# Two small operations of a layer norm's statistics, made by GpSimd instead of VectorE

## The chip, the cores and the metric

The kernel runs on one core of one Trainium2 chip. The metric is the device time of one execution in microseconds (us); three runs of the kernel before the change took 2557.42, 2558.41 and 2559.56 us, and their median, 2558.41 us, is the time before.

## The reference

Sixty-four images of 12 channels are summed over 16x16 patches, mixed to 192 features and joined with 128 text tokens to 324 tokens a sequence. Two blocks follow, each on a layer-normalised copy of the running sum `h`. Cut to what matters here:

```python
def _layernorm(x, axis=-1, eps=1e-05):
    m = jnp.mean(x, axis=axis, keepdims=True)
    v = jnp.var(x, axis=axis, keepdims=True)
    return (x - m) / jnp.sqrt(v + eps)
...
h = _L0_tok_ref(x, L0_tok_channel_weights)      # pooled patches times channel weights
h = jnp.concatenate([h, txt], axis=1)
h = h + _L0_attn_ref(_layernorm(h, axis=-1), ...)   # normalises once more, projection, causal conv, silu, gated scan
h = h + _L0_ffn_ref(_layernorm(h, axis=-1), ...)    # shared feed-forward + top-2 of 8 experts
```

The first block begins with a layer norm of its own, so the kernel folds two norms in a row into one: the variance is scaled by `1 + EPS` and `EPS*EPS` is added before the power of -1/2. Before the feed-forward block the norm is plain: factor 1, offset `EPS`.

## The kernel before, in words

The 64 sequences are worked off in 32 pairs. A sequence is three tiles of 108 tokens (`TM`), one token per partition, 192 features along the free axis. Everything is software-pipelined: each engine has an order written out by hand (`PE_ORDER`, `ACT_ORDER`, `DVE_ORDER`, `POOL_ORDER`, `SP_ORDER`, lines 22 to 70), in which `stats:1@2` means "step `stats` of sequence 1 of the pair that is two pairs ahead". One iteration of all five orders finishes one pair and starts another. The engines follow their orders strictly, and only semaphores tie them together.

What is queued on the engines around the changed operations:

- **VectorE (DVE)** pools image chunks (`pool`, line 1105), multiplies and splits operands for TensorE (`hid`, `mixAlo`, `dClo` and others, lines 1310 and 1127), runs the conv taps (L1134) and the scan, does the routing (`rt`, `rankd`, `weigh`: lines 1211 to 1265, with the weights of the gates in L1239 to L1249) and the statistics. The steps `stats` (of `h`, before the first block) and `statsf` (of `hf`, before the feed-forward) come four times in an iteration: both sequences of a pair in each. Each calls `stats_of` (L1113): three `bn_stats` (L1115), a one-element memset behind a semaphore (L1111), three `bn_aggr` (L1119) into `mv` (mean and variance per token), then, after a wait on its own `bn_aggr`, two operations of 108x3 elements: L1122, `rstd <- mv`'s variance times a slope plus an offset, and L1123, `negm <- -mean`. The last one releases GpSimd.
- **GpSimd (POOL)** has `rstd` and `rstdf` (`rstd_of`, L734): the power -1/2 (L736, in place in `rstd`), and after a wait for it `shift = negm * rstd` (L738), which releases ScalarE. Its other work: `addy` (L745 and L746: `h += y` from `yz`, and a copy to `zs`), `scanin` (L752, L753), and indirect DMAs, whose descriptors it writes itself: `scat` scatters six groups of normalised rows to their experts (L759), `tscat` stores table entries (L766), and `badd` adds four groups of expert results to the output (L779). Its order in an iteration:

```python
POOL_ORDER = (
    "addy:1:0@-1 addy:1:1@-1 badd:2@-6 rstd:1@0 scanin@-1 tscat@-2 scat:1@-2 rstdf:0@-1 rstdf:1@-1 "
    "badd:0@-5 addy:0:0@0 badd:1@-5 addy:0:1@0 rstd:0@1 scat:0@-1 "
)
```

- **ScalarE (ACT)** applies `rstd` and `shift` to the tiles (`norm`, `normf`, L898), evacuates PSUM and computes silu, exp and tanh.
- **TensorE (PE)** transposes the normalised tiles (L1544) and runs all products (L1522).

`scat:0` waits for `weigh:0` on VectorE (`s_row`, set by L1249). In VectorE's order `weigh:1` stands after `rankd:1`, which waits for a product of TensorE.

Of the kernel before, what the change touches and what calls it, by code (L numbers as in the profile page):

```python
# [10 lines left out]
ALU = mybir.AluOpType  # L11
# [102 lines left out]
def build(nc, x, txt, cw, ln_g, ln_b, W_in, b_in, W_conv, b_conv, W_xp, b_xp, W_dt, b_dt, W_us, b_us,  # L114
# [7 lines left out]
    TM = L // 3  # L122
# [9 lines left out]
    EPS = 1e-5  # L132
# [19 lines left out]
    with ctx:  # L152
        def sb(name, shape, dt=F32):
            return ctx.enter_context(nc.sbuf_tensor(name, shape, dt))

        def sem(name):
            return ctx.enter_context(nc.semaphore(name))
# [35 lines left out]
        h = sb("h", [P, 2, 2, 3, D])  # L193
        hf = sb("hf", [P, 2, 2, 3, D])
        res = sb("res", [P, 2, 3, D])
        stats = sb("stats", [P, 4, 3, 6])
        mv = sb("mv", [P, 4, 3, 2])
        rstd = sb("rstd", [P, 4, 3])
        negm = sb("negm", [P, 4, 3])
# [111 lines left out]
        s_job = {k: sem(f"{k}_product") for k in ("poolp", "mixA", "mixC", "in", "act", "dtds", "us", "mlpA", "mlpC",  # L311
                                                  "route", "rank", "tab", "bTA", "bTC")}
        s_tokens = sem("tokens_in_h")
        s_stat, s_mv, s_var, s_rstd_c, s_rstd, s_norm = (sem(n) for n in (
            "stats_chain", "mean_var", "variance_scaled", "rstd_chain", "rstd_and_shift", "normalised"))
        s_statf, s_mvf, s_varf, s_rstdf_c, s_rstdf, s_normf = (sem(n) for n in (
            "mlp_stats_chain", "mlp_mean_var", "mlp_variance_scaled", "mlp_rstd_chain", "mlp_rstd_and_shift", "mlp_normalised"))
        s_mixAhi, s_mixAlo, s_mixChi, s_mixClo = (sem(n) for n in ("mixA_hi", "mixA_lo", "mixC_hi", "mixC_lo"))
        s_mlpAhi, s_mlpAlo, s_mlpChi, s_mlpClo = (sem(n) for n in ("mlpA_hi", "mlpA_lo", "mlpC_hi", "mlpC_lo"))
        s_xin, s_tap, s_acted, s_yz, s_hy = (sem(n) for n in ("conv_input", "conv_taps", "conv_silu", "yz_evacuated", "h_plus_y"))  # L320
# [33 lines left out]
        def wait(eng, s, value):  # L354
            if isinstance(value, int) and value <= 0:
                return
            eng.wait_ge(s, value)
# [14 lines left out]
        def exists(name, q):  # L372
            return q.within(0, NG - 1) if name in BLOCK_OPS else q.within(0, NP - 1)
# [292 lines left out]
        def _(pool):  # L666
# [64 lines left out]
            pool.wait_ge(s_const, 2)  # L731
            pool.memset(begun_at[:, :], 0.0).then_inc(s_tick, 1000)

            def rstd_of(q, b, k, ready, chain_sem, done):  # L734
                wait(pool, ready, q.at(2, b + 1))
                pool.tensor_tensor(rstd[0:TM, k, :], rstd[0:TM, k, :], power[0:TM, :], ALU.pow).then_inc(chain_sem, 1)  # L736
                wait(pool, chain_sem, q.at(2, b + 1))
                pool.tensor_tensor(shift[0:TM, k, :], negm[0:TM, k, :], rstd[0:TM, k, :], ALU.mult).then_inc(done, 1)  # L738

            def add_y(q, b, k):  # L740
                wait(pool, s_yz, q.at(4, 2 * b + k + 1))
                m = slice(0, 2) if k == 0 else slice(2, 3)
                if (b, k) == (0, 0):
                    wait(pool, s_job["dtds"], q.at(1))
                pool.tensor_tensor(h[0:TM, q.z, b, m, :], h[0:TM, q.z, b, m, :], yz[0:TM, b, m, 0:D], ALU.add)  # L745
                pool.tensor_copy(zs[0:TM, :, m, NST * b:NST * (b + 1)],  # L746
                                 yz[0:TM, b, m, D:NX].rearrange("p m (k n) -> p k m n", k=2)).then_inc(s_hy, 1)

            def scan_inputs(q):
                wait(pool, s_exp2, q.at(1, 1))  # L750
                wait(pool, s_sp, q.at(4, 3))
                pool.tensor_tensor(sc[5][:, :], sc[6][:, :], sc[6][:, :], ALU.mult)  # L752
                pool.tensor_tensor(sc[2][:, :], sc[2][:, :], sc[6][:, :], ALU.mult).then_inc(s_ab, 1)  # L753

            def scatter(q, b):
                wait_first(pool, (s_pos, q.at(2, b + 1)), (s_row, q.at(2, b + 1)))
                for r in range(2):
                    for m in range(3):
                        pool.indirect_dma_start(xs[:, :], bass.IndirectOffsetOnAxis(ap=pos[0:TM, q.z, b, 3 * r + m:3 * r + m + 1], axis=0),  # L759
                                                xnf[0:TM, q.z, b, m, :], None).then_inc(s_scat[q.z][b], 16)  # L760
# [21 lines left out]
            def iteration(i):  # L782
                for name, b, k, off in POOL_STEPS:
                    q = i.plus(off)
                    if not exists(name, q):
                        continue
                    if name == "rstd":
                        rstd_of(q, b, b, s_var, s_rstd_c, s_rstd)
                    elif name == "rstdf":
                        rstd_of(q, b, 2 + b, s_varf, s_rstdf_c, s_rstdf)  # L790
                    elif name == "addy":
                        add_y(q, b, k)
                    elif name == "scanin":
                        scan_inputs(q)
                    elif name == "scat":
                        scatter(q, b)
                    elif name == "tscat":
                        store_table(q)
                        if q.m is None and q.c == NP - 1:
                            store_parts()  # L800
                    elif name == "badd":
                        add_block(q, b)
                    else:
                        raise AssertionError(name)
# [3 lines left out]
            for t in range(TAIL_BLOCKS):  # L808
# [3 lines left out]
                j, n = Index(None, NG + t // 3), t % 3  # L812
# [274 lines left out]
        def _(dve):  # L1087
# [21 lines left out]
            def settle(s, value):  # L1109
                wait(dve, s, value)  # L1110
                dve.memset(settled[:, :], 0.0)  # L1111

            def stats_of(q, b, k, src, chain_sem, aggregated, done, slope, offset):  # L1113
                for m in range(3):
                    ins = dve.bn_stats(stats[0:TM, k, m, :], src[0:TM, m, :])  # L1115
                ins.then_inc(chain_sem, 1)
                settle(chain_sem, q.at(2, b + 1))
                for m in range(3):
                    ins = dve.bn_aggr(mv[0:TM, k, m, :], stats[0:TM, k, m, :])  # L1119
                ins.then_inc(aggregated, 1)  # L1120
                wait(dve, aggregated, q.at(2, b + 1))
                dve.tensor_scalar(rstd[0:TM, k, :], mv[0:TM, k, :, 1], slope, offset, ALU.mult, ALU.add)  # L1122
                dve.tensor_scalar(negm[0:TM, k, :], mv[0:TM, k, :, 0], -1.0, None, ALU.mult).then_inc(done, 1)  # L1123

            def split_lo(dst, src, hi, hi_ready, value, done):
                wait(dve, hi_ready, value)
# [227 lines left out]
            def step(name, b, k, q):  # L1354
                if name == "stats":
                    wait(dve, s_tokens, q.at(2, b + 1))
                    wait(dve, s_txt[q.z][b], q.half(32, 32))
                    stats_of(q, b, b, h[:, q.z, b], s_stat, s_mv, s_var, 1.0 + EPS, EPS * EPS)
                elif name == "statsf":
                    wait(dve, s_hf, q.at(4, 2 * b + 2))  # L1360
                    stats_of(q, b, 2 + b, hf[:, q.z, b], s_statf, s_mvf, s_varf, 1.0, EPS)
                elif name == "mixAlo":
                    split_lo(mixA_lo[:, :], bank("mixA", b)[:, 0:L], mixA_hi[:, :], s_mixAhi, q.at(2, b + 1), s_mixAlo)
                elif name == "mixClo":
# [106 lines left out]
            for part, rr in ((0, P), (1, R)):  # L1471
                chain(dve.memset(uslT[part][:, :, :], 0.0))
                for b in range(2):
                    for m in range(3):
                        at = 32 * m + NST * b
                        dve.tensor_copy(uslT[part][:, 3 * b + m, at:at + NST], acc[0:rr, 0, NST * part:NST * (part + 1)])
                        ins = dve.tensor_tensor(uslT[part][:, 3 * b + m, 96:97], col[0:rr, USC + part:USC + part + 1],
                                                col[0:rr, XPC + part:XPC + part + 1], ALU.add)
# [4 lines left out]
            for part, w in ((0, routeA), (1, routeC)):  # L1483
                chain(dve.tensor_copy(w[:, 0:16], rt_st[:, part, :]))
                ins = dve.tensor_tensor(w[:, 16:32], rt_st[:, part, :], w[:, 0:16].bitcast(F32), ALU.subtract)
# [331 lines left out]
```

## Time and profile before

| | |
|---|---|
| median of three runs | 2558.41 us (2557.42 to 2559.56) |
| the profiled execution, its own time | 2549.66 us |
| its span, first to last instruction | 2547.9 us |
| TensorE busy | 2329.7 us, 91% |
| VectorE busy | 2179.1 us, 86%, 7357 instructions |
| ScalarE busy | 1389.6 us, 55% |
| GpSimd busy | 1407.7 us, 55%, 1474 instructions |
| VectorE `rstd<-mv` (L1122) and `negm<-mv` (L1123) | 128 each, 21.7 and 20.6 us |
| GpSimd power (L736) | 128, 142.9 us |
| GpSimd `shift` (L738) | 128, 38.7 us |

A busy time is the sum of the durations of an engine's instructions, and the share is of the span. Small instructions overlap their neighbours (the next one starts before the last one's end), so the step from one start to the next says more than a duration. TensorE's ends are modelled. The chain of waits is followed back from the last instruction; with a window it shows which engine set the pace there.

### The profile page before, as it was taken

The numbers are of one execution on the slowest core, as the hardware profiler recorded it, in microseconds if no ns is written. First come the engines' busy times: TensorE is split into PE (matmuls) and PEld (weight loads), VectorE is DVE, ScalarE is ACT, GpSimd is POOL, SyncE is SP. The second block draws the span as 40 slices with busy tenths as digits, with TensorE's granted clock in tenths as the row PEclk, the third lists the DMA queues.
The fourth block names the chain that finished last, engine by engine and source line by source line (L and its number), as shares of the span: only waits on it lengthen the run. The fifth ranks groups of instructions, "written<-read, shape, count | busy, mean of one in ns | idle before, by whom it ended". The sixth has DMA issues, their size and how long they took to land.

```text
span 2547.9 us, 51309 instructions
## 1 busy us (share of the span) xinstructions
PE 2329.7 (91%) x15666; PEld 2197.1 (86%) x15666; DVE 2179.1 (86%) x7357; ACT 1389.6 (55%) x3371; POOL 1407.7 (55%) x1474
## 2 busy tenths in 40 slices
PE   3488899999999999999999999999999999998673
PEld 2378889999999999999999999999999999997663
DVE  4688999999999999999999999999999999874331
ACT  0455456556656556565556566556665566653432
POOL 2133336555555656665555556566665555666555
PEclk9689999999999999999999999999999999998886
DMA  5455556666666666666666666666666665456661
GB/s 170 145 174 180 166 178 167 177 176 171 168 183 170 171 179 173 179 172 180 176 173 167 177 185 161 176 178 175 176 177 176 176 171 157 96 130 177 170 161 42
DMA packets 348429, 423.82 MB, mean 166 GB/s; under 512 B 59267, under 2 KB 312516, under 8 KB 334716
## 3 DMA queue, kind: packets, MB, share of 16 engines
q1 hardware_dynamic: 256242, 353.63, 43.5%
q0 software_dynamic: 86048, 64.96, 16.4%
q10 hardware_dynamic: 5866, 1.95, 0.4%
q8 instruction: 127, 2.08, 0.3%
q14 instruction: 146, 1.20, 0.1%
HBM read 329.47 MB, written 95.78 MB: 167 GB/s over the span
## 4 chain that ended last, share of the span: by engine, by line
PE 45%; DVE 31%; issue 9%; DMA 6%; POOL 4%; ACT 2%; SPq 1%; ACTq 1%; DVEq 0%; POOLq 0%
PE gu L1522 16%; PE misc L1522 13%; PE acc L1522 12%; DVE pooled L1105 5%; DMA out_dram<-y,idx 4%; DVE conv L1134 3%; DVE hid L1310 3%; DVE res L1316 2%; POOL out_dram L816 2%; PE misc L1544 2%; DMA ring<-in_x_dram 2%; POOL out_dram L779 2%; PE misc L1624 2%; DVE gsc L1239 1%; DVE stats L1115 1%
## 5 line engine op out<-in xcount | busy, mean ns | idle before, releaser
L779 POOL DMA_INDIRECT out_dram<-y,idx x360 | 586.2, 1628 | 181.0 <-issue 107.5
L759 POOL DMA_INDIRECT expert_rows<-xnf,pos x384 | 385.7, 1004 | 175.0 <-issue 114.1
L1522 PE MATMUL acc<-dnw,hid 128*108 128x192 f32 x2304 | 440.7, 330 | 0.0
L1105 DVE TENSOR_REDUCE pooled<-ring 128x28 f32<-128x448 f32 x672 | 396.4, 610 | 45.3 <-DMA ring<-in_x_dram 44.0
L736 POOL TENSOR_TENSOR rstd<-rstd,power 108x3 f32<-108x3 f32 x128 | 142.9, 1116 | 524.4 <-DVE negm L1123 524.4
L1522 PEld LDWEIGHTS acc<-dnw,hid 128*108 128x108 f32 x2304 | 366.9, 174 | 6.1
L1134 DVE SCALAR_TENSOR_TENSOR conv<-xin,taps,conv 128x324 f32<-128x324 f32 x576 | 323.2, 562 | 15.7
L1522 PE MATMUL gu<-mlpA_hi,upA_hi 128*128 128x324 f32 x768 | 284.7, 371 | 0.2
L1522 PE MATMUL misc<-actw,conv 128*108 128x224 f32 x1152 | 243.3, 357 | 8.0 <-ACT conv L913 6.5
L1522 PE MATMUL gu<-mlpC,upC_lo 128*128 128x324 f32 x768 | 240.1, 313 | 0.0
L1522 PE MATMUL gu<-mlpA_hi,upA_lo 128*128 128x324 f32 x768 | 239.3, 312 | 0.0
L1522 PE MATMUL gu<-mlpA_lo,upA_hi 128*128 128x324 f32 x768 | 239.2, 311 | 0.0
L1522 PE MATMUL gu<-mlpC,upC_hi 128*128 128x324 f32 x768 | 239.1, 311 | 0.0
L1522 PE MATMUL gu<-xA_hi,wb 128*128 128x432 f32 x624 | 206.7, 413 | 18.0 <-DMA wb<-expert_weights 13.2
L959 ACT ACTIVATE hid<-gu 128x324 f32<-128x324 f32 x384 | 168.1, 438 | 96.8 <-PE acc L1522 68.5
L1522 PEld LDWEIGHTS misc<-actw,conv 128*108 128x108 f32 x1152 | 197.3, 176 | 25.1 <-issue 5.1
L745 POOL TENSOR_TENSOR h<-h,yz 108x384 f32<-108x384 f32 (+1 forms) x128 | 119.8, 936 | 157.2 <-ACT yz L919 148.4
L1310 DVE TENSOR_TENSOR hid<-gu,hid 128x324 f32<-128x324 f32 x384 | 188.6, 492 | 12.3 <-PE gu L1522 5.3
L987 ACT ACTIVATE y<-acc,gk 108x192 f32<-108x192 f32 x416 | 140.5, 423 | 99.7 <-DMA out_dram<-y,idx 86.3
L1522 PE MATMUL acc<-wb,dA_hi 128*108 128x192 f32 x832 | 158.7, 274 | 38.5 <-ACT y L987 34.3
L1522 PE MATMUL gu<-xC,wb 128*128 128x432 f32 x624 | 176.1, 364 | 0.0
L1522 PEld LDWEIGHTS acc<-wb,dA_hi 128*108 128x108 f32 x832 | 122.3, 186 | 48.4 <-issue 48.1
(304 smaller groups left out, 6254.7 us busy)
## 6 DMA issues: line engine op xcount, KB each, us to landing
ring<-in_x_dram SPq DMA_DIRECT2D x1344, 112.0 KB
wb<-expert_weights SPq DMA_DIRECT2D x104, 1152.0 KB, 6.4
rows<-expert_rows SPq DMA_DIRECT2D x93, 330.8 KB
out_dram<-res SPq DMA_DIRECT2D x64, 243.0 KB
out_dram<-y,idx POOLq DMA_INDIRECT x416
expert_weights<-wb SPq DMA_DIRECT2D x8, 768.0 KB, 8.3
expert_rows<-xnf,pos POOLq DMA_INDIRECT x384
h<-in_txt_dram SPq DMA_DIRECT2D x64, 81.0 KB
```

Of the source, the lines that this page charges most:

```text
L736: pool.tensor_tensor(rstd[0:TM, k, :], rstd[0:TM, k, :], power[0:TM, :], ALU.pow).then_inc(chain_sem, 1)
L745: pool.tensor_tensor(h[0:TM, q.z, b, m, :], h[0:TM, q.z, b, m, :], yz[0:TM, b, m, 0:D], ALU.add)
L759: pool.indirect_dma_start(xs[:, :], bass.IndirectOffsetOnAxis(ap=pos[0:TM, q.z, b, 3 * r + m:3 * r + m + 1], axis=0), xnf[0:TM, q.z, b, m, ...
L779: pool.indirect_dma_start(out_rows, bass.IndirectOffsetOnAxis(ap=idx[0:TM, j.z, n, t:t + 1], axis=0), y[0:TM, p, t, :], None, compute_op=A ...
L816: pool.indirect_dma_start(out_rows, bass.IndirectOffsetOnAxis(ap=idx[0:TM, j.z, n, k:k + 1], axis=0), y[0:TM, (j.z + n) % 2, k, :], None, ...
L959: act.activation(hid[:, u % 3, :], gu[:, 2 * slot_no("gate", u), 0:L], ACT.Silu).then_inc(s_sil, 1)
L987: ins = act.activation(y[0:TM, p, t, :], acc[0:TM, t // 2, D * (t % 2):D * (t % 2 + 1)], ACT.Copy, scale=gk[0:TM, p, 1, t:t + 1])
L1105: dve.tensor_reduce(pooled[:, tile, 2 * G * j:2 * G * (j + 1)], ring[:, c % RING, :].rearrange("p (t k) -> p t k", k=PATCH), AX_X, ALU.add ...
L1134: dve.scalar_tensor_tensor(conv[:, b, e, :], xin[:, e, 2 - j:2 - j + L], taps[:, e, 2 - j:3 - j], conv[:, b, e, :], ALU.mult, ALU.add).the ...
L1310: dve.tensor_tensor(hid[:, u % 3, :], gu[:, 2 * slot_no("gate", u) + 1, 0:L], hid[:, u % 3, :], ALU.mult).then_inc(s_hid, 1)
L1316: ins = dve.scalar_tensor_tensor(res[0:TM, b, m, :], acc[0:TM, m // 2, D * (m % 2):D * (m % 2 + 1)], alpha[0:TM, q.z, b, m:m + 1], hf[0:TM ...
L1522: return nc.tensor.matmul(dst, w, m, start=start, stop=stop)
```

## The change

Both operations move from VectorE's `stats_of` into GpSimd's `rstd_of`. VectorE's last `bn_aggr` now releases GpSimd. GpSimd makes `negm`, then `rstd`, waits for them, takes the power, waits, and makes `shift`. The semaphore on which VectorE waited for its own `bn_aggr` is gone; GpSimd's chain semaphore counts two instead of one.

```diff
-            def rstd_of(q, b, k, ready, chain_sem, done):
+            def rstd_of(q, b, k, ready, chain_sem, done, slope, offset):
                 wait(pool, ready, q.at(2, b + 1))
+                pool.tensor_scalar(negm[0:TM, k, :], mv[0:TM, k, :, 0], -1.0, None, ALU.mult)
+                pool.tensor_scalar(rstd[0:TM, k, :], mv[0:TM, k, :, 1], slope, offset, ALU.mult, ALU.add).then_inc(chain_sem, 1)
+                wait(pool, chain_sem, q.at(4, 2 * b + 1))
                 pool.tensor_tensor(rstd[0:TM, k, :], rstd[0:TM, k, :], power[0:TM, :], ALU.pow).then_inc(chain_sem, 1)
-                wait(pool, chain_sem, q.at(2, b + 1))
+                wait(pool, chain_sem, q.at(4, 2 * b + 2))
                 pool.tensor_tensor(shift[0:TM, k, :], negm[0:TM, k, :], rstd[0:TM, k, :], ALU.mult).then_inc(done, 1)
...
-            def stats_of(q, b, k, src, chain_sem, aggregated, done, slope, offset):
+            def stats_of(q, b, k, src, chain_sem, done):
...
                 for m in range(3):
                     ins = dve.bn_aggr(mv[0:TM, k, m, :], stats[0:TM, k, m, :])
-                ins.then_inc(aggregated, 1)
-                wait(dve, aggregated, q.at(2, b + 1))
-                dve.tensor_scalar(rstd[0:TM, k, :], mv[0:TM, k, :, 1], slope, offset, ALU.mult, ALU.add)
-                dve.tensor_scalar(negm[0:TM, k, :], mv[0:TM, k, :, 0], -1.0, None, ALU.mult).then_inc(done, 1)
+                ins.then_inc(done, 1)
```

The callers pass the slopes and offsets to `rstd_of` in place of `stats_of`. Nothing else changes.

## Rows read from the trace of the kernel before

**Rows 1.** Busy time by engine, 420 to 2094 us; count, clock, DMA share, GB/s.
```profile
420.00:2094.00 1674.00, 1652.48 (x11438) 1571.15 (x11438) 1584.32 (x5394) 1001.20 (x2447) 1006.84 (x1031) 1.00 0.65 175
```
**Rows 2.** Chain of waits, 1080 to 1152 us: start, length, what.
```profile
1080.38 0.58 PE misc L1522 x2
...
1124.14 0.18 DVE rb L1255
...
1126.22 1.58 DVE gsc L1239
...
1149.56 0.60 DVE xC L1127
```
**Rows 3.** TensorE's waits, 427 to 2094 us: total us, times, longest.
```profile
PE misc L1522 <- DVE us L1195: 7.2, 24, 0.4
PE misc L1522 <- DVE xC L1127: 6.8, 24, 0.3
...
PE acc L1522 <- DVE res L1316: 2.2, 13, 0.2
```
**Rows 4.** Timeline of VectorE through one `stats:1`: start, length, instruction.
```profile
1134.65 0.21 DVE L1119 BATCH_NORM_AGGREGATE mv<-stats 108x2 f32<-108x6 f32 x2
1134.90 0.17 DVE L1122 TENSOR_SCALAR rstd<-mv 108x3 f32<-108x3 f32 x1
1134.98 0.16 DVE L1123 TENSOR_SCALAR negm<-mv 108x3 f32<-108x3 f32 x1
1135.05 0.20 DVE L1291 SCALAR_TENSOR_TENSOR c<-misc,c 16x1 f32<-16x1 f32 x1
```
**Rows 5.** Timeline of GpSimd in the set-up, a small TENSOR_SCALAR.
```profile
10.31 0.18 POOL L708 TENSOR_SCALAR c<-c 16x1 f32<-16x1 f32 x1
```
**Rows 6.** Timeline of GpSimd, one iteration: `rstdf:0`, `rstd:0`, `scat:0`, `addy:1`.
```profile
1084.37 0.88 POOL L736 TENSOR_TENSOR rstd<-rstd,power 108x3 f32<-108x3 f32 x1 [6.61 <-DVE negm L1123]
1085.34 0.63 POOL L738 TENSOR_TENSOR shift<-negm,rstd 108x3 f32<-108x3 f32 x1
...
1116.17 1.50 POOL L736 TENSOR_TENSOR rstd<-rstd,power 108x3 f32<-108x3 f32 x1
1117.75 0.20 POOL L738 TENSOR_TENSOR shift<-negm,rstd 108x3 f32<-108x3 f32 x1
1119.12 1.09 POOL L759 DMA_INDIRECT expert_rows<-xnf,pos  x1 [1.17 <-DVE xnf L1249]
...
1126.71 1.01 POOL L745 TENSOR_TENSOR h<-h,yz 108x384 f32<-108x384 f32 x1
...
1127.86 0.61 POOL L745 TENSOR_TENSOR h<-h,yz 108x192 f32<-108x192 f32 x1
1128.43 0.20 POOL L746 COPY zs<-yz 108x32 f32<-108x32 f32 x1
```
**Rows 7.** Timeline of ScalarE, `normf:0` of the same iteration.
```profile
1086.44 1.43 ACT L898 ACTIVATE xnf<-hf,shift,rstd 108x192 f32<-108x192 f32 x3
```
**Rows 8.** Timeline of VectorE, same iteration: `weigh:0`, `weigh:1` and the gates behind.
```profile
1117.34 0.17 DVE L1239 TENSOR_SCALAR gsc<-gsc 108x3 f32<-108x3 f32 x1
...
1118.08 0.16 DVE L1249 TENSOR_TENSOR xnf<-gsc 108x3 f32<-108x3 f32 x1
...
1126.14 1.65 DVE L1239 TENSOR_SCALAR gsc<-gsc 108x3 f32<-108x3 f32 x1
...
1129.25 0.17 DVE L1336 TENSOR_TENSOR gk<-gk,rows 108x4 f32<-108x4 f32 x1
```
**Rows 9.** Timeline of VectorE six iterations earlier, where `rstd:0` ran late.
```profile
698.61 0.18 DVE L1239 TENSOR_SCALAR gsc<-gsc 108x3 f32<-108x3 f32 x1
...
710.35 0.19 DVE L1336 TENSOR_TENSOR gk<-gk,rows 108x4 f32<-108x4 f32 x1
```
**Rows 10.** Timeline of GpSimd there, the first DMA of `scat:0`.
```profile
700.65 1.09 POOL L759 DMA_INDIRECT expert_rows<-xnf,pos  x1 [0.61 <-issue]
```

More of the change, by code:

```diff
@@ L313, in build @@
         s_tokens = sem("tokens_in_h")
[L314 to L317, printed above, removed]
+        s_stat, s_var, s_rstd_c, s_rstd, s_norm = (sem(n) for n in (
+            "stats_chain", "mean_var", "rstd_chain", "rstd_and_shift", "normalised"))
+        s_statf, s_varf, s_rstdf_c, s_rstdf, s_normf = (sem(n) for n in (
+            "mlp_stats_chain", "mlp_mean_var", "mlp_rstd_chain", "mlp_rstd_and_shift", "mlp_normalised"))
         s_mixAhi, s_mixAlo, s_mixChi, s_mixClo = (sem(n) for n in ("mixA_hi", "mixA_lo", "mixC_hi", "mixC_lo"))
@@ L787, in iteration @@
                     if name == "rstd":
-                        rstd_of(q, b, b, s_var, s_rstd_c, s_rstd)
+                        rstd_of(q, b, b, s_var, s_rstd_c, s_rstd, 1.0 + EPS, EPS * EPS)
                     elif name == "rstdf":
-                        rstd_of(q, b, 2 + b, s_varf, s_rstdf_c, s_rstdf)
+                        rstd_of(q, b, 2 + b, s_varf, s_rstdf_c, s_rstdf, 1.0, EPS)
                     elif name == "addy":
@@ L1357, in step @@
                     wait(dve, s_txt[q.z][b], q.half(32, 32))
-                    stats_of(q, b, b, h[:, q.z, b], s_stat, s_mv, s_var, 1.0 + EPS, EPS * EPS)
+                    stats_of(q, b, b, h[:, q.z, b], s_stat, s_var)
                 elif name == "statsf":
                     wait(dve, s_hf, q.at(4, 2 * b + 2))
-                    stats_of(q, b, 2 + b, hf[:, q.z, b], s_statf, s_mvf, s_varf, 1.0, EPS)
+                    stats_of(q, b, 2 + b, hf[:, q.z, b], s_statf, s_varf)
                 elif name == "mixAlo":
```

## The prediction

> **What bounds the kernel now.** Read the stretch of even work first [rows 1]: for 1674 us TensorE is busy 1652.48 us (98.7%), VectorE 1584.32 us (94.6%), at a granted clock of 1.00, which is 2.4 GHz; ScalarE and GpSimd stand at 60%. Two engines are nearly full, so shares don't say what an operation of VectorE is worth. The iteration lasts 69.8 us: the first instruction of `weigh:0` starts at 698.61 and at 1117.34 us, six iterations apart [rows 8, 9].
>
> The chain of waits over one iteration says who sets the pace where [rows 2]. From 1080.38 to about 1124 us it runs mostly on TensorE; VectorE takes over with `rb` at 1124.14 and keeps it until `xC`, which ends at 1150.16 and lets TensorE go on. So VectorE is the bound for 26 of 69.8 us. TensorE's waits confirm it [rows 3]: it waits 24 times, once an iteration, for `us` (0.30 us each) and 24 times for `xC` (0.28 us each), both in or at the end of VectorE's stretch, and 13 times for `res` (0.17 us each), in the middle of its own. All of that is 16.2 us in 24 iterations, 0.68 us in each. No relief of VectorE can give back more than this plus what the long queues of small gaps hide.
>
> **What is removed from VectorE.** In `stats:1` [rows 4] the pair of `bn_aggr` starts at 1134.65, L1122 at 1134.90, L1123 at 1134.98, and the next step's L1291 at 1135.05. Small instructions follow each other here every 0.07 us, and L1122 comes 0.04 us after the `bn_aggr` have ended (1134.86) because it waits for them. Without both operations and that wait, L1291, which needs neither, follows the second `bn_aggr` (start near 1134.72) at about 1134.80: 0.25 us earlier. By durations it would be 0.33 us; the step between starts decides, since they overlap. Four `stats` steps save 1.0 us of VectorE's iteration.
>
> Only one of the four, `stats:1`, lies in the stretch where VectorE sets the pace (1124 to 1150) [rows 2, 4]. Everything behind it up to `xC` is back to back on VectorE, so both of TensorE's waits end 0.25 us sooner: 24 x 0.25 = 6.0 us. The other three, `statsf:0` (done just ahead of 1084.37 [rows 6]), `statsf:1` and `stats:0`, lie in TensorE's stretch. They cost nothing there except at `res`, behind all three: 0.75 us less work ahead of it should remove its 2.2 us [rows 3]. The work that hides the rest is TensorE's queue of products; if that cover were gone each would be worth 0.25 us too. Sum: 6.0 + 2.2 = 8.2 us. Set-up and the last pairs, where little is even, I count at nothing.
>
> **What is added to GpSimd.** Two TENSOR_SCALARs of 108x3 and one wait per step. No such operation stands in the trace at that size. From below: a COPY behind another operation brings the end forward by 0.16 us (yz ends at 1128.47, `zs` at 1128.63) [rows 6], and the wait by 0.08 us (the power ends at 1117.67, `shift` starts at 1117.75), so 0.16 + 0.16 + 0.08 = 0.4 us, or 0.28 us if the first hides as VectorE's does. From above: the set-up's TENSOR_SCALAR lasts 0.18 us [rows 5], with a wait each 0.26 us, 0.52 us for two, and 0.6 us if 108 partitions are dearer than 16. I take 0.43 us, near the pair that runs without a wait between. That is 128 x 0.43 = 55 us on an engine that is idle 40% of the time; only the places where someone waits for it count.
>
> - `rstdf:0`: GpSimd idled 6.61 us until VectorE's `negm` was done and started the power at 1084.37 [rows 6]. It is now released by the `bn_aggr`, 0.27 us earlier, so the power moves by +0.43 - 0.27 = +0.16 us. Its `shift` ended at 1085.97, `normf:0` starts on ScalarE at 1086.44 [rows 7]: 0.47 us of slack, and `shift` itself had lasted 0.63 us instead of 0.20. Hidden. `rstdf:1` has the same sum and several us of slack.
> - `rstd:1` queues behind `badd:2`'s DMAs, is 0.43 us late, and is followed by `scanin`, `tscat` and `scat:1`, whose users are microseconds away. Hidden.
> - `rstd:0` is the delicate one. Behind it stands `scat:0`, six scatters, and behind those `addy:1:0` [rows 6]. `shift` starts at 1117.75, `weigh:0` ends at 1118.24 [rows 8], the first scatter starts 0.88 us later, at 1119.12. A `shift` up to 0.49 us later is still not later than `weigh:0`. With 0.43 us more, less the 0.1 us that `rstdf:1` and the DMAs behind it gain from VectorE's lead, the scatters stay where they are.
>
> **The shared lock.** What `scat:0` triggers matters because `weigh:1` on VectorE stops for it: L1239 starts at 1126.14 and lasts 1.65 us where the same instruction in `weigh:0` lasts 0.17 [rows 8]; it ends at 1127.79, just behind GpSimd's `h<-h,yz` (1126.71 to 1127.72) [rows 6]. That stall is the 1.58 us on the chain [rows 2]. A later `scat:0` would therefore seem to lengthen VectorE's stretch one for one. But the trace has the experiment: six iterations earlier the first scatter started 2.04 us behind `weigh:0`'s start instead of 1.78 [rows 9, 10], 0.26 us late, and the gates behind the stall (L1336) started 11.74 us behind it instead of 11.91 [rows 6, 8, 9]. Late scatters only redistribute the stall between the instructions of `weigh:1` and the second lock by `yz`. I put the bill at 0, between -0.17 and +0.26 us an iteration.
>
> The Trainium skill (SBUF — State Buffer, Who interferes with whom) says that a VectorE operation in a two-port mode and a GpSimd operation exclude each other for a whole instruction, the second one waiting it out. For `h<-h,yz` this trace agrees, with 1.65 us. For the power it does not: L1239 of `weigh:0` ran 0.17 us at 1117.34, inside the power that ended at 1117.67 [rows 6, 8].
>
> **Sum.** Span 2547.9 - 8 = 2540 us; the execution's own time, 2549.66 us, becomes 2541.7. The median of the runs shown is 8.75 us above that execution, so 2558.4 - 8 = 2550.5 us. No change within 0.2%, about 5.1 us, is what a measurement can't tell from nothing.
>
> **The rivals.**
>
> 1. *The gain is eaten by `rstd:0`.* `shift` passes `weigh:0`, and the scatters, the lock and VectorE's stall come 0.25 us later. For it: the slack of 0.49 us is close to the 0.43 us added. Against: the late case, where nothing was lost [rows 9, 10]. Then 0.25 - 0.25 = 0 and perhaps the 2.2 us of `res`: 2557 us.
> 2. *Slower: the same delay, larger than the gain.* GpSimd's operations cost 0.3 us each or are themselves held by the lock, `shift` comes 0.7 us later, `scat:0` 0.4 to 0.6 us later, `weigh:1` with it: 26 x (0.5 - 0.25) = +6.5 us, 2565 us. It decides from 0.25 us of delay at 1119.12 on. Against: the one-for-one rule failed in the late case [rows 9, 10].
> 3. *Slower: the power holds the lock.* With 0.43 us more the power runs from about 1117.2 to 1118.1, over the whole of `weigh:0`. If VectorE were shut out, L1239 would wait from 1117.34 to 1118.1, 0.76 us, and `scat:0` and the stall with it: 26 x (0.76 - 0.25) = +13 us, 2571 us. Against: the row at 1117.34, which passed through the power's second half [rows 6, 8]. By the Trainium skill's rule named above (SBUF — State Buffer, Who interferes with whom) this would be the outcome.
> 4. *All of VectorE's saving counts.* The hidden steps were nearly critical too, and TensorE's 0.68 us of waits an iteration all go: 24 x 0.68 = 16 us, 2542 us. For it: VectorE is 94.6% busy and almost never idle in TensorE's stretch. Against: the waits for `us` and `xC` stand behind `stats:1` alone.
>
> **Chances.** Forecast 0.50 (own range 2547 to 2554), rival 1 0.20, rival 2 0.14, rival 3 0.04, rival 4 0.12. The range of eight in ten takes in rival 4's end and rival 1, and rival 2's lower half: 2542 to 2562 us. Faster by over 0.2% (below 2553.3): 0.45 of the forecast and all of rival 4, 0.57. Within 0.2%: 0.05 of the forecast, rival 1 and 0.03 of rival 2, 0.28. Slower: 0.15.
>
> **What would show it.** Right: VectorE's two rows are gone, the step from the last `bn_aggr` to L1291 is about 0.08 us after the pair's second start; the iteration is 69.5 us; TensorE's wait for `us` falls from 0.30 to about 0.05 us each, that for `xC` stays, that for `res` is gone; GpSimd's power starts about 0.35 us behind the release; the first scatter keeps its 0.88 us behind `weigh:0`. Wrong: scatters over 1.1 us behind `weigh:0` with L1336 later than 11.9 us behind its start (rivals 1, 2), L1239 of `weigh:0` above 0.3 us (rival 3), all of TensorE's waits gone (rival 4), or new long VectorE instructions at other places, where GpSimd's moved work now holds the lock; this last I could not price.

## The result and the profile after

The changed kernel takes 2535.20 us (median of four runs, 2532.33 to 2537.93) where the kernel before takes 2557.91 us beside it (2556.94 to 2559.56). The ratio is 0.991, with a 95% interval of 0.9893 to 0.9928: faster by 22.7 us. The forecast was 8 us faster, 2550.5 us, and the range ended at 2542. The sign was right. The forecast was a third of what came, and the time lies beyond even rival 4.

The profiled execution of the changed kernel took 2536.56 us, with a span of 2534.8 us. Busy times from its page; of the last row the columns are count, busy us and mean ns, then idle time before it and its releaser:

```profile
PE 2320.4 (92%) x15666; PEld 2196.4 (87%) x15666; DVE 2147.7 (85%) x7101; ACT 1389.1 (55%) x3371; POOL 1483.0 (59%) x1730
...
L736 POOL TENSOR_SCALAR negm<-mv 108x3 f32<-108x3 f32 x128 | 62.9, 491 | 444.3 <-DVE mv L1122 444.3
```

VectorE lost 256 instructions and 31 us of busy time; GpSimd gained 256 instructions and 75 us. The stretch of even work, in the columns of [rows 1]:

```profile
420.00:2094.00 1674.00, 1661.37 (x11559) 1587.60 (x11558) 1575.93 (x5279) 1009.96 (x2472) 1078.36 (x1238) 1.00 0.65 177
```

TensorE is busy for 99.2% of it instead of 98.7%, at the same granted clock of 1.00. Over 24 iterations, from the fifth `weigh:0` to the 29th, an iteration lasts 69.05 us instead of 69.80. That is 24 x 0.75 = 18 us. The other 4.7 us lie outside these iterations, and what is left points at the set-up: the fifth `weigh:0` starts at 417.78 us instead of 419.40 (and at 415.94 instead of 422.04 in the second profiles of the two kernels, below). The end, behind the 29th `weigh:0`, lasts 453.4 or 459.6 us in the kernel before and 459.9 or 453.3 us in the changed one, so it tells nothing of the change. A short end is most of why the first profile of before lies 8.7 us under its median.

TensorE's waits after, from 427 to 2080 us (engine and line waited for; us in total, times, longest):

```profile
PE misc L1522 <- DVE xC L1127: 6.8, 24, 0.3
PE misc L1589 <- DVE mixA_lo L1127: 3.0, 13, 0.4
PE misc L1522 <- DVE us L1195: 1.9, 4, 1.1
```

Against [rows 3], the wait for `xC` is as it was, the one for `us` fell from 24 times to 4, and the one for `res` is gone. (TensorE waits for `us` and `xC` because VectorE makes them, and for `res` because VectorE has to read `acc` into it before TensorE may write `acc` again.) The list before has a fourth wait, in the place where [rows 3] has its dots, and the prediction did not count it:

```profile
PE misc L1589 <- DVE mixA_lo L1127: 2.3, 13, 0.2
```

It is the wait of the transposes of `zs` (L1589) for the buffer that `mixAlo` on VectorE reads. The change leaves it (3.0 us after). The waits for `us` and `res` are 5.3 + 2.2 = 7.5 us less in the list, and 18 us went. The experiments begin at that gap.

`stats:1` on VectorE, start and length, answering to [rows 4]:

```profile
1539.97 0.22 DVE L1122 BATCH_NORM_AGGREGATE mv<-stats 108x2 f32<-108x6 f32 x2
1540.11 0.17 DVE L1291 SCALAR_TENSOR_TENSOR c<-misc,c 16x1 f32<-16x1 f32 x1
```

The next step's L1291 starts 0.14 us behind the pair of `bn_aggr` where it started 0.40 us behind it: 0.26 us saved, 0.25 forecast. GpSimd around `rstd:0`, answering to [rows 6]:

```profile
1521.55 0.80 POOL L749 COPY zs<-yz 108x32 f32<-108x32 f32 x1
1521.73 0.86 POOL L736 TENSOR_SCALAR negm<-mv 108x3 f32<-108x3 f32 x1
1522.65 0.20 POOL L737 TENSOR_SCALAR rstd<-mv 108x3 f32<-108x3 f32 x1
1522.94 0.89 POOL L739 TENSOR_TENSOR rstd<-rstd,power 108x3 f32<-108x3 f32 x1
1523.91 0.20 POOL L741 TENSOR_TENSOR shift<-negm,rstd 108x3 f32<-108x3 f32 x1
1524.72 1.11 POOL L762 DMA_INDIRECT expert_rows<-xnf,pos  x1 [0.61 <-issue]
```

And `weigh:0`, `weigh:1` and the gates on VectorE in the same iteration, answering to [rows 8]:

```profile
1522.63 0.17 DVE L1239 TENSOR_SCALAR gsc<-gsc 108x3 f32<-108x3 f32 x1
...
1531.45 0.15 DVE L1239 TENSOR_SCALAR gsc<-gsc 108x3 f32<-108x3 f32 x1
...
1532.05 1.79 DVE L1248 TENSOR_SCALAR xnf<-gsc 108x3 f32<-108x3 f32 x1
...
1534.57 0.17 DVE L1336 TENSOR_TENSOR gk<-gk,rows 108x4 f32<-108x4 f32 x1
```

GpSimd's step is longer than forecast. At `rstd:0`, from the end of the preceding operation to the start of `shift`, it takes 1.56 us where it took 0.93, so 0.63 us more; at `rstd:1` it is 0.72 us more on average, and at the two `rstdf`, from the first operation's start, 0.59 and 0.60. The forecast was 0.43. (The 0.86 us of `negm` overlap the copy ahead of it, which ends at 1522.35; only 0.24 us of them come behind that end.) `shift` now starts at 1523.91, behind the end of `weigh:0` (about 1523.49), and the first scatter stands 2.09 us behind the start of `weigh:0` instead of 1.78. That is the premise of rivals 1 and 2. Yet the gates (L1336) stand at +11.94 us where they stood at +11.91, and on average over 24 iterations at +11.74 instead of +11.86. The long stop is still there and falls on another instruction, here L1248 with 1.79 us: the forecast's late case had said that nothing would be lost, and nothing was.

### The profile page after: what moved, and what is told of

Read it like the earlier page. It is cut to its first block, busy times and chain, and to the rows that moved or that the text cites. A ratio compares the mean times of both kernels' runs of the same rounds, so it can differ in the third digit from the quotient of the medians.

```text
span 2534.8 us, 51309 instructions
## 1 busy us (share of the span) xinstructions
PE 2320.4 (92%) x15666; PEld 2196.4 (87%) x15666; DVE 2147.7 (85%) x7101; ACT 1389.1 (55%) x3371; POOL 1483.0 (59%) x1730
## 4 chain that ended last, share of the span: by engine, by line
PE 49%; DVE 27%; issue 8%; DMA 7%; POOL 6%; SPq 1%; ACTq 1%; ACT 1%; DVEq 0%; POOLq 0%
PE gu L1522 19%; PE misc L1522 15%; PE acc L1522 12%; DVE pooled L1108 4%; DMA out_dram<-y,idx 4%; DVE conv L1134 3%; DVE hid L1310 3%; POOL out_dram L782 2%; DMA ring<-in_x_dram 2%; PE misc L1544 2%; POOL out_dram L819 2%; PE misc L1624 2%; DVE res L1316 1%; DVE stats L1118 1%; DVE sc L1181 1%
## 5 line engine op out<-in xcount | busy, mean ns | idle before, releaser
L762 POOL DMA_INDIRECT expert_rows<-xnf,pos x384 | 398.8, 1039 | 154.2 <-issue 127.1
L736 POOL TENSOR_SCALAR negm<-mv 108x3 f32<-108x3 f32 x128 | 62.9, 491 | 444.3 <-DVE mv L1122 444.3
```

Of the source, the lines that this page charges most:

```text
L736: pool.tensor_scalar(negm[0:TM, k, :], mv[0:TM, k, :, 0], -1.0, None, ALU.mult)
```

## Experiments

Ratios are to the kernel before, run beside each; the interval is that of 95%. The labels e0 to e15 are those by which the expectations name each other. In the edits, orders are those of the hand-written lists, and dots stand for lines left out. An instruction is called held where it lasts longer than the same instruction elsewhere beside no such work of GpSimd. A "step" of TensorE below is the time from the start of the product ahead of a waiting one to the waiting one's start, by the timeline.

**Both kernels once more (e0).** No edit.

> The kernel before, unchanged, for a second profile: the first profiled execution was 8.7 us below the median of its timed runs. If the iterations are all 69.8 us again, the 8.7 us lie in set-up and end or between runs; if some iterations are 0.3 to 1.5 us longer, the even work itself falls out of step now and then, and one profile understates it.

> The changed kernel, unchanged, on the chip and in the rounds of e5 and e6: 0.9893 to 0.9928 of the kernel before, as in the first result (20 to 27 us faster), more than e1 and e2 together gave (4 and 7 us). All theories expect this; it checks that the sum of the parts is short of the whole on one chip too.

Before: 2558.74 us for the profiled execution, span 2557.0 us, even iterations of 69.80 us again. After: 2534.97 us, ratio 0.9923 (0.9907 to 0.9939), iterations of 69.07 us. The even work repeats to 0.02 us. The first profile of before is shorter than this second one in the set-up (2.6 us) and the end (6.2 us), not in the even work, so the even iterations can be compared to some hundredths of a us.

**The change for `stats:1` alone (e1), and for the other three alone (e2).**

```diff
+MOVED = (1,)
...
             # in rstd_of, on GpSimd
+                if k in MOVED:
+                    pool.tensor_scalar(negm[0:TM, k, :], mv[0:TM, k, :, 0], -1.0, None, ALU.mult)
...
             # in stats_of, on VectorE
+                if k in MOVED:
+                    ins.then_inc(done, 1)
+                    return
```

In e2, `MOVED` is `(0, 2, 3)`. The index `k` is 0 and 1 for `stats`, 2 and 3 for `statsf`.

> Only stats:1, the one of the four in VectorE's own stretch, has its two operations made by GpSimd. Theory A (the prediction's terms, resized: TensorE's step in front of the `us` products was 0.60 us instead of 0.15, the one behind `res` 0.47 instead of 0.15): the step in front of `us` falls by 0.25 us or a little more, the one behind `res` stays; 24 x 0.25 = 6 us and with set-up and end 6 to 9 us faster, ratio 0.9965 to 0.9975. Rival B (the gain comes from GpSimd's later scatters that dodge the shared lock): as rstd:0 is not touched, the lock is as before and the gain stays at most 6 us, the step of `us` not below 0.35 us. Rival C (all four count alike): a quarter of the 22.7 us, 5.7 us.

> The other three statistics (stats:0, statsf:0, statsf:1) have their two operations made by GpSimd, stats:1 not. The prediction gave these 2.2 us. Theory A: the step behind `res` falls from 0.47 to 0.15 us, 26 x 0.32 = 8 us, and the step in front of `us` stays near 0.60 unless the lock helps; 8 to 10 us faster. Rival B (the lock): rstd:0's extra work is in this one, so the scatters come late here and the lock's part of the gain, 0.1 to 0.2 us an iteration (3 to 5 us), comes on top: 12 to 15 us. Rival C (all four alike): 17 us.

`stats:1` alone: 2550.83 us, 0.9984 (0.9974 to 0.9993), 4 us, under the 6 of the forecast's step. The other three: 2547.99 us, 0.9974 (0.9963 to 0.9985), 7 us, three times the 2.2 us that the prediction gave them. Together 11 of 22 us. So one step was too large, one too small, and the two need each other.

Where `stats:1`'s gain goes stands on two timelines. In the kernel before, L1139 on VectorE, the first instruction of `sp0`:

```profile
1135.80 0.20 DVE L1139 TENSOR_SCALAR sc<-sc 96x108 f32<-96x108 f32 x1
```

and GpSimd's indirect DMA beside it:

```profile
1134.78 1.57 POOL L779 DMA_INDIRECT out_dram<-y,idx  x1 [0.30 <-issue]
```

With only `stats:1` moved (there L1139 is L1150 and L779 is L786), VectorE:

```profile
1131.51 0.21 DVE L1126 BATCH_NORM_AGGREGATE mv<-stats 108x2 f32<-108x6 f32 x2
1131.64 0.17 DVE L1302 SCALAR_TENSOR_TENSOR c<-misc,c 16x1 f32<-16x1 f32 x1
1132.33 0.41 DVE L1150 TENSOR_SCALAR sc<-sc 96x108 f32<-96x108 f32 x1
```

and GpSimd:

```profile
1131.64 1.57 POOL L786 DMA_INDIRECT out_dram<-y,idx  x1 [0.30 <-issue]
```

In the kernel before the instruction starts 1.02 us into the indirect DMA that GpSimd issues (0.93 to 1.03 in all 24 iterations) and takes 0.20 us. VectorE's lead brings it to 0.69 us into it, and it takes 0.41. It does so in 22 of 24 iterations. With the other three moved GpSimd's DMA comes later, the instruction stands 0.61 to 0.63 us into it in 10 of 24 iterations, and it takes up to 0.49. Such a place, VectorE and then GpSimd:

```profile
1271.07 0.49 DVE L1150 TENSOR_SCALAR sc<-sc 96x108 f32<-96x108 f32 x1
```

GpSimd:

```profile
1270.46 1.57 POOL L786 DMA_INDIRECT out_dram<-y,idx  x1 [0.30 <-issue]
```

In the changed kernel VectorE is as early as in e1 and GpSimd's DMA 0.5 us later. VectorE:

```profile
1540.83 0.20 DVE L1139 TENSOR_SCALAR sc<-sc 96x108 f32<-96x108 f32 x1
```

GpSimd:

```profile
1540.57 1.57 POOL L782 DMA_INDIRECT out_dram<-y,idx  x1 [0.30 <-issue]
```

0.26 us into the DMA it is free again, in 20 of 24 iterations (22 in the second profile). Over all kernels here the instruction is held when it starts between 0.61 and 0.72 us into the DMA, 65 times, and each time it ends 1.09 to 1.11 us into it; it takes 0.18 to 0.24 us when it starts up to 0.57 or from 0.92 us on. The Trainium skill (SBUF — State Buffer, Who interferes with whom) lists `tensor_scalar` among the VectorE operations that can contend with GpSimd for the shared port pair. The trace agrees for a part of the DMA only, with the 0.41 us above.

**`sp0` ahead of `tabd1` (e5)**, to take L1139 out of that spot; the kernel before with the same swap (e6) is the control.

```diff
-stats:1@2 tabd1@0 sp0@1
+stats:1@2 sp0@1 tabd1@0
```

> As e1 (only stats:1 moved), and in VectorE's order the step sp0, whose first instruction is L1139 in the kernel before (sc<-sc 96x108), stands ahead of tabd1 instead of behind it. Theory A2: in e1 that instruction lasted 0.41 us instead of 0.20 in 22 of 24 iterations because it now reached the lock 0.69 us into an indirect DMA of badd:2, which is held from about 0.6 to 0.9 us of such a DMA; 0.9 us earlier it misses the lock, lasts 0.20 us, and the whole 0.3 us of stats:1 count: 8 to 10 us faster than before, 4 to 5 us more than e1. Rival: the stall is of the instruction's own operands or of ScalarE (L1139 waits for its exp), then it is longer here and the gain stays at e1's 4 us or less.

> The control for e5: the same swap of sp0 and tabd1 in the kernel before, where L1139 lasted 0.20 us in each iteration. Theory A2: there is no stall to take away, so no change, within 2 us. Rival (the swap is good by itself, as the softplus chain with ScalarE starts earlier): 4 us or more faster, as in e5.

With `stats:1` moved: 2544.24 us, 0.9951 (0.9938 to 0.9965), 12 us instead of 4. Without it: 2555.92 us, 1.0003 (0.9994 to 1.0013). The swap is worth nothing by itself and 8 us where L1139 had been held. The iteration is 0.53 us shorter, though, and by durations only 0.33 us was removed. The rest is a second held place that the kernel before has in each iteration, in the step `sp1` on VectorE:

```profile
1138.03 0.37 DVE L1151 TENSOR_TENSOR sc<-sc 96x108 f32<-96x108 f32 x1
1138.44 0.37 DVE L1153 TENSOR_TENSOR sc<-sc,khalf 96x108 f32<-96x108 f32 x1
```

beside GpSimd's `scanin`:

```profile
1137.92 0.36 POOL L752 TENSOR_TENSOR sc<-sc 96x108 f32<-96x108 f32 x1 [0.35 <-ACT sc L943]
1138.25 0.44 POOL L753 TENSOR_TENSOR sc<-sc 96x108 f32<-96x108 f32 x1
```

In e5 the two have run before `scanin` starts at 1132.12:

```profile
1131.47 0.27 DVE L1162 TENSOR_TENSOR sc<-sc 96x108 f32<-96x108 f32 x1
1131.77 0.27 DVE L1164 TENSOR_TENSOR sc<-sc,khalf 96x108 f32<-96x108 f32 x1
```

On average over 24 iterations the two take 0.38 and 0.37 us in the kernel before (and in its control e6), 0.27 and 0.47 in e1, 0.27 and 0.28 in e5, 0.27 and 0.30 in the changed kernel. So e1 frees one and holds the other longer, and e5 frees both. VectorE makes `us` 29.33 us behind the start of `weigh:0` before, 0.12 us earlier in e1 and 0.51 us earlier in e5: about 0.3 us from `stats:1` and 0.21 us from the two of `sp1`. In e1 the hold at L1139 had cost 0.2 us, and without that lead nothing was won at `sp1` either.

**The two operations on GpSimd, and VectorE unchanged (e3).**

```diff
                 wait(pool, ready, q.at(2, b + 1))
+                pool.tensor_scalar(spare[0:TM, 0, :], mv[0:TM, k, :, 0], -1.0, None, ALU.mult)
+                pool.tensor_scalar(spare[0:TM, 1, :], mv[0:TM, k, :, 1], 1.0, 1e-5, ALU.mult, ALU.add).then_inc(chain_sem, 1)
+                wait(pool, chain_sem, q.at(4, 2 * b + 1))
```

> VectorE works as before; GpSimd makes two operations of the same size more in each of the four steps, into a tile that nobody reads. This is the price of the added work alone. The prediction said 0 (between -0.17 and +0.26 us an iteration). Theory A: 0, within 3 us. Rival B: the late scatters alone shorten VectorE's stop in weigh:1: 3 to 6 us faster. Rivals 1 and 2 of the prediction: slower by 0.25 to 0.5 us an iteration, 6 to 13 us.

2556.48 us, 1.0002 (0.9991 to 1.0012), iterations of 69.80 us. The added work costs nothing by itself, at its real size of 0.6 to 0.7 us a step. Rivals 1 and 2 fall. It is a balance, though: with `scanin` later the two instructions of `sp1` are free here too (0.21 us), and between `res` and `us` VectorE loses 0.16 us again.

**`result:1` earlier**, in the kernel before (e4) and in the changed one (e7): the same relief for `res` (made by `result:1`) without the change.

```diff
-pool:17@2 stats:0@2 pool:18@2 pool:19@2 pool:20@2 result:1@-1
+pool:17@2 result:1@-1 stats:0@2 pool:18@2 pool:19@2 pool:20@2
```

> The kernel before with one step moved in VectorE's order: result:1 stands ahead of stats:0 and three pooling steps instead of behind them. Nothing is moved to GpSimd. Theory A: the step behind `res` falls from 0.47 to 0.15 us, as in the changed kernel, so this alone is worth 0.32 us an iteration, 8 us; the step of `us` stays 0.60. If the step behind `res` were TensorE's own (ScalarE's silu in the chain, not VectorE's queue), nothing changes.

> The changed kernel with result:1 ahead of stats:0 and three poolings, as in e4. In the changed kernel TensorE's step behind `res` is 0.15 us already, its own pace. Theory A: nothing is left there, so no further gain, within 3 us of the changed kernel (ratio to before 0.990 to 0.9935). Rival (the reorder is good by itself, whatever the step): 8 to 10 us more, ratio 0.988 or less.

Kernel before: 2545.85 us, 0.9961 (0.9948 to 0.9975), 10 us for the one wait that the list prices at 2.2 us [rows 3]. Changed kernel: 2535.71 us, 0.9914 (0.9899 to 0.9929), the same as without the swap, since `res` is no longer late there. How 2.2 us become 8 to 10 shows on TensorE's timeline at that place, before the change:

```profile
1100.34 0.31 PE L1522 MATMUL gu<-mlpC,upC_lo 128*128 128x324 f32 x1
1100.80 0.41 PE L1522 MATMUL acc<-wb,dA_hi 128*108 128x192 f32 x2
```

and after it:

```profile
1575.07 0.31 PE L1522 MATMUL gu<-mlpC,upC_lo 128*128 128x324 f32 x1
1575.22 0.35 PE L1522 MATMUL acc<-wb,dA_hi 128*108 128x192 f32 x2
```

The product in front has a modelled length of 0.31 us, but where nothing is late the next one starts 0.15 us behind its start. With `res` late, it starts 0.46 us behind. The list counts only what lies behind the modelled end, here 0.15 us. That idle time is 0.14 to 0.21 us in every iteration, and the list shows the 13 that are above 0.15 us. The real loss is 0.47 - 0.15 = 0.32 us in each of 24 iterations, 7.7 us; the step behind it is 0.06 us shorter as well. The same at `us`, before:

```profile
1146.54 0.31 PE L1522 MATMUL gu<-mlpC,upC_lo 128*128 128x324 f32 x1
1147.10 0.87 PE L1522 MATMUL misc<-usw,us 97*108 97x192 f32 x4 [0.25 <-DVE us L1195]
```

and after:

```profile
1551.81 0.31 PE L1522 MATMUL gu<-mlpC,upC_lo 128*128 128x324 f32 x1
1552.01 0.87 PE L1522 MATMUL misc<-usw,us 97*108 97x192 f32 x4
```

Listed 0.25 us here, start to start 0.56 instead of 0.20. On average over 24 iterations these steps are, for `us` and `res`: before 0.61 and 0.47, `stats:1` alone 0.51 and 0.48, the other three 0.74 and 0.15, `result:1` early 0.61 and 0.15, `sp0` first 0.17 and 0.47, the change 0.28 (median 0.16) and 0.15. Laid beside the kernel before product by product, the changed kernel's TensorE gains in these two places, 0.33 us at `us` and 0.38 at `res`, and hardly anywhere else (0.75 us in all). At `us` VectorE is 0.35 us earlier: by about 0.3 us through `stats:1`, by 0.18 through `sp1`, which `scanin` no longer meets, and 0.13 us are lost again between `res` and `us`. The step at the transposes of `zs`, the fourth wait, is 0.48 us before and after.

**The power straight from `mv` (e10)**, in the changed kernel: neither engine makes the two operations. This kernel leaves out the scale, the offset and the sign, so it serves for its time alone.

```diff
-                pool.tensor_scalar(negm[0:TM, k, :], mv[0:TM, k, :, 0], -1.0, None, ALU.mult)
-                pool.tensor_scalar(rstd[0:TM, k, :], mv[0:TM, k, :, 1], slope, offset, ALU.mult, ALU.add).then_inc(chain_sem, 1)
...
+                pool.tensor_tensor(rstd[0:TM, k, :], mv[0:TM, k, :, 1], power[0:TM, :], ALU.pow).then_inc(chain_sem, 1)
+                wait(pool, chain_sem, q.at(2, b + 1))
+                pool.tensor_tensor(shift[0:TM, k, :], mv[0:TM, k, :, 0], rstd[0:TM, k, :], ALU.mult).then_inc(done, 1)
```

> The changed kernel without the two operations on either engine: GpSimd takes the power of the variance and multiplies it with the mean, so the scale, the offset and the sign are left out. VectorE's saving without GpSimd's 0.7 us. If only the amount of work counted, this would be the fastest, at or below the changed kernel (ratio 0.992 or less). Theory A2 (where L1139 meets the DMA lock decides): GpSimd is early again as in the kernel before, VectorE is 0.3 us earlier, so the first instruction of sp0 sits 0.69 us into an indirect DMA in most iterations and lasts 0.41 us, as in e1; the step behind `res` is 0.15. Then -0.1 - 0.38 = -0.5 us an iteration, 12 to 14 us faster than before (0.9945 to 0.9955): slower than the changed kernel by 7 to 9 us although it does less.

2537.27 us, 0.9931 (0.9918 to 0.9945): faster than expected, and still no faster than the changed kernel, which does more. The intervals of the two overlap; the mean iteration is 69.34 us here and 69.05 there. L1139 takes 0.40 us in 23 of 24 iterations, 0.70 us into the DMA, and the two of `sp1` are at 0.38 and 0.37 us again. So GpSimd's added work is not only free; by its delay it keeps the DMA and `scanin` out of VectorE's way.

**`addy:1` behind `badd:2` (e8)**, in the changed kernel, to keep GpSimd's 384-element addition off `weigh:1`.

```diff
-addy:1:0@-1 addy:1:1@-1 badd:2@-6 rstd:1@0
+badd:2@-6 addy:1:0@-1 addy:1:1@-1 rstd:1@0
```

> The changed kernel with GpSimd's addy:1:0 and addy:1:1 behind the four DMAs of badd:2 instead of ahead of them, so that weigh:1 on VectorE meets no h<-h,yz. The stop of about 2 us in weigh:1 goes. TensorE still waits 0.43 us an iteration (start to start, less its own 0.15) behind `xC`. Theory A: VectorE's stretch is shorter by over 1 us, the step in front of `us` stays 0.15, that behind `xC` goes: 24 x 0.28 to 0.43 = 7 to 10 us faster than the changed kernel, ratio to before 0.987 to 0.989. Rival: the two additions only move the lock to stats:1 and sp0 on VectorE, and nothing is won or up to 5 us lost.

2704.73 us, 1.0584 (1.0568 to 1.0599), a miss: what was moved has a user on TensorE, the transposes of `zs`. From 427 to 2220 us:

```profile
PE misc L1589 <- POOL zs L749: 124.0, 24, 5.7
```

The long stop in `weigh:1` did go. What is left is 0.38 us at most; in 17 of 24 iterations an instruction of 0.15 us takes 0.30 us or more, beside the last scatter of `scat:0`. So the scatter can hold VectorE too. In the kernel before L1239 starts 0.44 us into that scatter (1125.70 to 1126.69) and ends just behind the addition that follows it: its 1.65 us are a part of the scatter and the whole 1.01 us of the addition.

**The best guess from these parts (e11)**: `stats:1` moved alone, `sp0` first and `result:1` early.

> Only stats:1 moved to GpSimd, sp0 ahead of tabd1 (e5) and result:1 early (e4). Theory A: both of TensorE's steps are closed without the other three moves, -0.52 - 0.34 = -0.86 us an iteration, 21 us and with set-up 21 to 24 us faster, ratio 0.9905 to 0.992, level with the changed kernel. If the other three moves had a worth of their own (less work on VectorE), it would stay 5 us or more behind it.

2530.45 us, 0.9909 (0.9894 to 0.9924). One step out of four moved, and the two places put right by order, give as much as the whole change: relief at `us` and at `res` is enough for the change's gain. Its iterations last 68.91 us.

**`weigh:1` behind two poolings**, in the kernel before (e13) and in the changed one (e14), so that VectorE pools while GpSimd adds, instead of standing still.

```diff
-pool:5@3 weigh:1@0 bgk:1@-3 pool:6@3 pool:7@3 dClo:0@-3
+pool:5@3 pool:6@3 pool:7@3 weigh:1@0 bgk:1@-3 dClo:0@-3
```

> The kernel before with weigh:1 and bgk:1 behind two more poolings (pool:6, pool:7) in VectorE's order, so that GpSimd's h<-h,yz runs beside poolings, which it doesn't block. Theory A: the stop of 1.65 + 0.4 us goes to 0.5 us or less, VectorE's stretch is over 1 us shorter, TensorE's steps in front of `us` (0.61 us) and behind `xC` both close, the one behind `res` (0.47) stays: 24 x (0.45 + 0.28) = 17 us faster, ratio 0.992 to 0.9945. Rival: other two-port instructions of VectorE (gates, dC) run into the lock in its place and the time stays within 3 us.

> The same swap in the changed kernel. There only the step behind `xC` (0.43 us from start to start against 0.15) is left of the three: 24 x 0.28 = 7 us faster than the changed kernel, ratio to before 0.988 to 0.990, and TensorE is then the only bound of the even iterations. Rival: no change from the changed kernel (0.992), if the wait behind `xC` is TensorE's own order and not VectorE's lateness.

Kernel before: 2530.99 us, 0.9902 (0.9886 to 0.9919), 25 us where 17 were expected. One swap of order gives what the whole change gives. VectorE's `weigh:1` there, beside the 1.65 us of [rows 8]:

```profile
1184.56 0.60 DVE L1105 TENSOR_REDUCE pooled<-ring 128x28 f32<-128x448 f32 x1
1186.00 0.62 DVE L1105 TENSOR_REDUCE pooled<-ring 128x28 f32<-128x448 f32 x1 [0.84 <-PE misc L1522]
1186.54 0.36 DVE L1239 TENSOR_SCALAR gsc<-gsc 108x3 f32<-108x3 f32 x1
...
1187.87 0.17 DVE L1336 TENSOR_TENSOR gk<-gk,rows 108x4 f32<-108x4 f32 x1
```

and GpSimd's addition:

```profile
1185.12 1.01 POOL L745 TENSOR_TENSOR h<-h,yz 108x384 f32<-108x384 f32 x1
```

The pooling at 1186.00 and its neighbours run beside the additions; the stop of 1.65 us is down to 0.36, and the gates come at +12.08 us with two poolings of 0.6 us already done, where they came at +11.91. `us` is 0.89 us earlier. On TensorE the step at `us` falls from 0.61 to 0.18 us. The wait for `xC`, which was to close, stays (6.1 us in 24 waits). What closes in its place is the one that nobody had counted, at the transposes of `zs`, before and in e13:

```profile
1131.69 0.39 PE L1589 MATMUL misc<-ident,zs 108*96 108x108 f32 x2 [0.20 <-DVE mixA_lo L1127]
```

```profile
1189.76 0.35 PE L1589 MATMUL misc<-ident,zs 108*96 108x108 f32 x2
```

From start to start this step falls from 0.48 to 0.16 us, 24 x 0.32 = 7.7 us. `mixAlo:0`, whose reading it waits for, stands shortly behind `weigh:1` in VectorE's order.

Changed kernel: 2525.94 us, 0.9885 (0.9869 to 0.9902), iterations of 68.67 us: 29 us, the best version of the study. The waits for `us` and `res` were gone already for the most part, so it adds only some 9 us to the change, and again not at `xC`: the step at `us` falls from 0.28 to 0.15 us and the one at `zs` from 0.48 to 0.28. TensorE's waits there, 427 to 2080 us:

```profile
PE misc L1522 <- DVE xC L1127: 5.6, 20, 0.3
PE misc L1589 <- DVE mixA_lo L1127: 1.3, 2, 1.1
```

**`bClo:2` ahead of a conv tap as well (e15)**, to take the wait for `xC`.

```diff
-hid:8@-1 conv:0:1@1 bClo:2@-4 hid:9@-1
+hid:8@-1 bClo:2@-4 conv:0:1@1 hid:9@-1
```

> e14 with bClo:2 (the split into `xC`) ahead of conv:0:1 in VectorE's order, 1.7 us earlier. If the wait is VectorE's order, TensorE's 0.28 us behind `xC` go in each iteration and come on top of e14: 24 x 0.28 = 7 us, ratio to the kernel before 0.9845 to 0.987. If it is TensorE's own, the ratio is e14's 0.9885.

2531.24 us, 0.9897 (0.9878 to 0.9915), a miss. The wait moves to the next operand behind it:

```profile
PE misc L1522 <- DVE hf L1203: 4.3, 21, 0.3
```

The median iteration is 68.62 us, as without the swap (68.66), but some last up to 71.2 us, for which no cause was sought.

## Why the prediction was wrong

The sign was right, and so was half of the mechanism: VectorE's shorter queue releases TensorE at `us` and `res`. The size was wrong, 8.2 us for 22.7. Step by step:

1. *The failed step: "should remove its 2.2 us", at `res`.* The runs put it at 7 us (the other three alone), 10 us (`result:1` early) and 24 x 0.32 = 7.7 us by the steps. The term came from the list of waits, which counts idle time behind a modelled end: the first 0.16 us of every wait are missing, and so is every wait whose idle time is 0.15 us or less. The iteration's part behind `us` became 0.39 us shorter, 9.4 us in 24.
2. *"both of TensorE's waits end 0.25 us sooner: 24 x 0.25 = 6.0 us."* VectorE's 0.25 us was right (0.26). The part up to `us` became 0.36 us shorter, 8.6 us in 24. But it isn't `stats:1`'s alone: that gives 0.10 to 0.12 us by itself, because L1139 then runs into GpSimd's DMA. The rest comes from GpSimd's own delay, which moves this DMA and `scanin` to where VectorE doesn't meet them. The prediction had named such holds "at other places" and left them without a price; that they give time back was in none of its cases. In so far the 6.0 us came near 8.6 by luck. The wait for `xC` did not change, since `xC` and TensorE's products of `us` both came 0.35 us earlier.
3. *The set-up, counted at nothing*, gives some 4 us (the two pairs of profiles differ by 1.6 and 6.1 us, and two profiles of one kernel by up to 2.6). It was not tested apart.
4. *GpSimd's 0.43 us a step* was 0.59 to 0.72, at the upper bound of 0.6 us or above it. The bill of 0 for it holds (1.0002 with the work added alone), though the slack of 0.49 us at `rstd:0`, which my working leaned on, was overrun. The late case [rows 9, 10] was the better evidence.
5. *Rival 3*, that the power holds the lock: with GpSimd's new operations and the power around it, L1239 of `weigh:0` takes 0.17 to 0.25 us in 23 of 24 iterations. In the one left it takes 0.41, and there it stands 0.69 us into an indirect DMA, not beside the power. The rival fell.
6. *Rival 4*, "TensorE's 0.68 us of waits an iteration all go", was meant as the most that could be had. The steps of `us` and `res` alone hold 0.46 + 0.32 = 0.78 us, and the change took 0.75. So its bound was false for the same reason as step 1, and the end of the range with it. The sum of 16.2 us had also left out the fourth wait, for `mixA_lo`: 2.3 us in the list, 7.7 us by the steps of e13.
7. *The stop in `weigh:1`* was on the chain [rows 2], and I weighed only whether it would be delayed. It was the largest single thing tried around the change, 25 us for a swap of order. My reading that `h<-h,yz` alone makes its 1.65 us was wrong as well: that addition lasts 1.01 us and starts 0.57 us behind L1239, which starts beside the last scatter.

What stays open: what the set-up gives and why, why the end is 453 us long in some profiles and 462 in another (e5), and why an indirect DMA holds VectorE in a part of its length only.

## What to carry to other kernels

Where an engine is over 98% busy and its ends are modelled, price a wait by the step from start to start against the same step where nothing is late, in all iterations, and not by the listed idle time. Read the whole list of waits, also the lines that seem small. Parts of a change that shift two engines against each other don't add up when one engine's work holds the other's at fixed spots: look which instruction comes to lie where. When the chain shows one long stop beside another engine's work, try first to put instructions there that this work doesn't hold.

## What the runs showed of the hardware

An indirect DMA that GpSimd issues, 1.57 us long on its timeline, holds back a VectorE TENSOR_SCALAR of 96x108 only when that starts 0.61 to 0.72 us into it (0.37 to 0.49 us instead of 0.20), and then until about 1.10 us into it; at 0.26, at 0.57 and from 0.92 us on it runs free. GpSimd's power of 108x3 doesn't hold VectorE back: L1239 takes 0.17 us inside it. Its addition of 108x384 (1.01 us) does, and together with the scatter ahead of it makes a stop of 1.65 us; a pooling (TENSOR_REDUCE, 0.62 us) runs through beside the same addition. GpSimd's two products of 96x108 (0.36 and 0.44 us) stretch VectorE's TENSOR_TENSORs of 96x108 from 0.27 to 0.37 or 0.47 us. A GpSimd TENSOR_SCALAR of 108x3 shows 0.20 to 0.24 us where GpSimd was free and 0.86 where its record begins ahead of its predecessor's end; behind that end it is 0.24 us too.
